# Start of a feed-forward / attention / feed-forward kernel: input loads cut into smaller pieces and reordered, the first expert's preparation re-sequenced

## The chip, the cores and the metric

One Trainium2 chip, all 8 cores in one launch. The metric is the device time in microseconds of the slowest core; the median of the runs is given. Each core takes half of the 128-token tiles of one of the four sequences (it stores 512 tokens, but computes the first feed-forward stage on all 1024, since attention needs all keys). Cores don't talk to each other; all read the same weights from memory.

## The reference, cut to what matters

```python
x = x + 0.5 * ffn(layernorm(x))      # stage 1: all 1024 tokens of the sequence on every core
x = x + attention(layernorm(x))      # 16 heads of 8, causal, relative factor on the scores
x = x + 0.5 * ffn(layernorm(x))      # stage 3: the 512 tokens that the core stores

def ffn(x):                          # all weights float32; 8 experts, two of them used per token
    h = x @ W_in + b_in              # 128 -> 128
    logits = h @ W_gate + b_gate     # 128 -> 8
    route = top-2 softmax weights of logits, zero for the other six experts
    mid = relu(einsum('nd,edh->neh', h, W1) + b1)      # 8 experts, 128 -> 512
    eout = einsum('neh,ehd->ned', mid, W2) + b2        # 512 -> 128
    return (sum over e of route[:, e] * eout[:, e]) @ W_out + b_out
```

## The kernel before, in words

Tokens stay in `X` (128 tokens on the partitions, 8 tiles of 128 features). The first stage works on two chunks (`c` = 0, 1) of 512 tokens and, in each, loops over the 8 experts (`e`). Float32 products are made of bf16 halves: a value `v` is split in `v_hi` = bf16(v) and `v_lo` = bf16(v - v_hi), and three bf16 matmuls (hi*hi, hi*lo, lo*hi) stand for one. The stage's parts, by the names in the code:

- Loads (SyncE's queue, in the order written): `X` of chunk 0, the constants `c1` (identity, the band's `shift`, the mask `neg`, small columns), the first parameters `par1` (`w_in`, `w_gate`, biases, `w_out`, `b2t`, `b_out`), the first piece of W1 and of W2 (two experts each; a "piece" is 512 KB), `X` of chunk 1, the second piece, `par2` (attention's weights), pieces three and four.
- `dve_layer_norm`: statistics, then a chain of small VectorE steps (an inverse root by three Newton rounds), then `xn`, four instructions. `pe_ffn_transposes` turns `xn` (L303), ScalarE copies it to `xnT` (L562), `pe_ffn_hidden` multiplies by `w_in` (L434), VectorE adds `b_in` into `h32` (L651), ScalarE makes `t_hi` (L567), VectorE `t_lo` (L657).
- `W2` is folded with `W_out`: `pe_fold(e)` (L336), ScalarE makes the high half with the factor 0.5 (`act_fold`, L343), VectorE the low half (`dve_fold`, L348). The biases are folded the same way (`pe_fold_bias`, L356; L361, L365, L369).
- `W1`'s high half is a copy by ScalarE, a piece (1024 columns) at a time (`act_w1_hi`, L316); GpSimd subtracts to get the low half, two instructions of 512 columns per piece (`pool_w1_lo`, L323). Both read SBUF only.
- `pe_ffn_gate` makes the logits (L443), VectorE adds `b_gate` (L663). `route_weights` (L671 to L703) is a chain of tiny VectorE steps, each waiting for the one before; the 12th (L690) releases ScalarE's exponential (`act_route_exp`, L573), which is needed for the rest of the chain.
- `up(c, e)`: for each of 4 slices `ht` three matmuls of 512 columns into PSUM bank `ht` (L489 to L491). ScalarE reads the bank twice: `mid32` (L616) and `mid_hi` (L619). VectorE makes `mid_lo` (L723, in `parts`; it reads `mid32` and `mid_hi`, both in SBUF). `down(c, e)`: 48 matmuls (L506 to L509), then VectorE adds the result, weighted by `route`, to `X` (L733).

Every engine runs its own list in the order written. In chunk 0 TensorE does `up(e)`, `down(e-1)`, `pe_fold(e+2)`. ScalarE does, ahead of expert 0, the second piece's W1 copy and fold 1, then the eight reads of `up(0)`, the bias half, the route's exponential; ahead of expert 1, the third piece's W1 copy and fold 2, then its eight reads. VectorE does 9 steps of the route chain, `dve_fold(1)`, then the four `mid_lo` of expert 0 with one route step behind each, `dve_fold(2)`, and so on. `mid32` is single buffered: a read L616 of expert e waits for the `mid_lo` of the same slice of expert e-1.

`pe_blank` issues matmuls on zeros whose result nobody reads: 36 at the start, 18 behind the hidden projection.

Of the kernel before, what the change touches and what calls it, by code (L numbers as in the profile page):

```python
# [14 lines left out]
F32 = mybir.dt.float32  # L15
BF16 = mybir.dt.bfloat16
I32 = mybir.dt.int32
ALU = mybir.AluOpType
# [3 lines left out]
P = 128  # L22
# [4 lines left out]
QS = TILES // 2  # L27
# [23 lines left out]
def columns(*widths):  # L51
    at, out = 0, {}
    for name, n in widths:
# [5 lines left out]
K1, K1_ALL = columns(("ident", P), ("shift", 320), ("neg", P), ("qlo", 1), ("klo", 1), ("klo0", 1), ("qbias", 1),  # L59
                     ("kbias", 1), ("pad", 1), ("order", EXPERTS), ("head", 4))  # L60
P1, P1_ALL = columns(("w_in", P), ("w_gate", EXPERTS), ("b_in", 1), ("b_gate", EXPERTS), ("b1", EXPERTS * HT),
                     ("w_out", P), ("b2t", PAIR), ("b_out", P))
P2, P2_ALL = columns(("bo", P), ("rel", CLIP + 1), ("wv", P),
# [26 lines left out]
def build(nc, x, k1, p1, p2, w1, w2, out):  # L90
    ctx = ExitStack()
    with ctx:
# [90 lines left out]
        s_k1, s_p1, s_p2 = sem("constants_loaded"), sem("first_parameters_loaded"), sem("parameters_loaded")  # L183
        s_st1 = [sem(f"w1_staged{k}") for k in range(PIECES)]
# [56 lines left out]
        BLANKS = (36, 18)  # L241
# [71 lines left out]

        def act_w1_hi(act, k):
            act.wait_ge(s_st1[k], 16)
            act.activation(weights[:, 0, piece(k)], stage[:, 0, piece(k)], ACT.Identity).then_inc(s_hi, 1)  # L316

        def pool_w1_lo(pool, k):

            pool.wait_ge(s_hi, k + 1)  # L320
            for half in range(2):
                cols = slice(k * PIECE + half * PIECE // 2, k * PIECE + (half + 1) * PIECE // 2)
                ins = pool.tensor_tensor(weights[:, 1, cols], stage[:, 0, cols], weights[:, 0, cols], ALU.subtract)  # L323
            ins.then_inc(s_lo, 1)
# [4 lines left out]
        def pe_fold(pe, e):  # L329

            b = fold_bank(e)
            if e % EPP == 0:
                pe.wait_ge(s_st2[e // EPP], 16)
# [18 lines left out]
        B2_BANK = 7  # L352

        def pe_fold_bias(pe):
            wait_bank(pe, B2_BANK)
# [92 lines left out]
        def ffn_pe(pe, n):  # L448
# [28 lines left out]
            def up(c, e):  # L477
                cols, width = tokens_of(n, c), width_of(n, c)
                if n == 1 and c == 0 and e % EPP == 0:
                    pe.wait_ge(s_lo, e // EPP + 1)  # L480
# [88 lines left out]

# [1035 lines left out]
```

## Time and profile before

| | us |
|---|---|
| median of 3 runs (lowest, highest) | 277.64 (276.64, 278.85) |
| the profiled execution's own time | 276.54 |
| its span, first to last instruction, slowest core (2) | 274.8 |
| spans of the eight cores | 272.9 to 274.8 |
| busy in the span: TensorE / VectorE / ScalarE / GpSimd | 252.7 / 228.3 / 200.0 / 83.7 |

All times in the rows are from the start of a core's span. The profiled execution's time is 1.7 us above its longest span; what lies between is start and end of the program. Unless another core is named, rows are of core 2.

### The profile page before, as it was taken

The page shows a single profiled execution, that of the slowest core. Times are in us where ns is not written, and L with a number is a line of the kernel's source. Part 1 is how long each engine was busy: PE and PEld are TensorE (multiplying, and loading weights), DVE is VectorE, ACT ScalarE, POOL GpSimd, SP SyncE. Part 2 cuts the span into 40 slices and gives each one's busy share as a digit, 9 for nine tenths or more (in the row PEclk, how much of TensorE's full clock was granted, in tenths as well). Part 3 has the DMA queues.
Part 4 walks back from the last instruction along what each step waited for, and adds up shares of the span by engine and source line. Part 5 has one row for each costly group of instructions (what it writes and reads, how often), then busy time and mean ns, then how long its engine had stood idle before and what let it go on. Part 6 is the DMA issues. An engine that isn't in the chain of part 4 may idle for free.

```text
span 274.8 us, 7747 instructions; the slowest of 8 cores (272.9 to 274.8 us)
## 1 busy us (share of the span) xinstructions
PE 252.7 (92%) x3014; PEld 190.1 (69%) x3040; DVE 228.3 (83%) x676; ACT 200.0 (73%) x376; POOL 83.7 (30%) x105
## 2 busy tenths in 40 slices
PE   8899899999999999997899798969999999999994
PEld 4576677776577766763567575746777769987893
DVE  3476999998789999998967879898778658877974
ACT  2378999887999889958486446445667788976980
POOL 6153003000014006435999624333346002200000
PEclk9999999999999999999999999999999999999999
DMA  7995000000000000000000000000000000000000
GB/s 142 242 342 178 4 1 2 2 0 2 1 2 0 4 2 0 4 0 2 0 4 2 1 2 4 0 2 2 1 2 2 2 4 2 0 4 19 2 2 19
DMA packets 3219, 6.94 MB, mean 25 GB/s; under 512 B 240, under 2 KB 1904, under 8 KB 3184
## 3 DMA queue, kind: packets, MB, share of 16 engines
q1 hardware_dynamic: 3184, 6.45, 8.3%
q8 instruction: 24, 0.39, 0.6%
q14 instruction: 11, 0.09, 0.1%
HBM read 6.19 MB, written 0.26 MB: 23 GB/s over the span
## 4 chain that ended last, share of the span: by engine, by line
PE 50%; DVE 26%; ACT 9%; issue 6%; DMA 5%; SPq 4%; DVEq 0%; ACTq 0%
DVE mid_lo L723 7%; PE PS L1288 7%; DMA stage_km<-w 5%; PE PS L1270 5%; PE PS L506 4%; PE PS L490 4%; PE PS L508 4%; PE PS L509 4%; ACT shared L616 4%; PE PS L491 4%; PE PS L489 3%; PE PS L1273 3%; DVE X L733 3%; PE PS L1234 3%; DVE shared L1403 2%
## 5 line engine op out<-in xcount | busy, mean ns | idle before, releaser
L616 ACT ACTIVATE shared<-PS,par 128x512 f32<-128x512 f32 (+1 forms) x128 | 73.0, 599 | 7.1 <-PE PS L491 4.9
L723 DVE TENSOR_TENSOR mid_lo<-shared,mid_hi 128x512 bf16<-128x512 f32 (+1 forms) x96 | 69.6, 732 | 9.9 <-ACT mid_hi L623 4.5
L1316 ACT ACTIVATE PT<-PS 128x512 f32<-128x512 f32 x80 | 45.1, 596 | 31.5 <-PE PS L1273 18.9
L506 PE MATMUL PS<-weights,mid_hi 128*128 128x128 bf16 x384 | 66.0, 219 | 0.8 <-DVE X L733 0.8
L508 PE MATMUL PS<-weights,mid_hi 128*128 128x128 bf16 x384 | 65.9, 219 | 0.0
L509 PE MATMUL PS<-weights,mid_lo 128*128 128x128 bf16 x384 | 65.9, 219 | 0.0
L619 ACT ACTIVATE mid_hi<-PS,par 128x512 bf16<-128x512 f32 x64 | 47.1, 736 | 0.0
L490 PE MATMUL PS<-t_lo,weights 128*128 128x512 bf16 (+1 forms) x128 | 41.7, 326 | 1.1 <-issue 0.5
L491 PE MATMUL PS<-t_hi,weights 128*128 128x512 bf16 (+1 forms) x128 | 41.7, 326 | 0.0
L489 PE MATMUL PS<-t_hi,weights 128*128 128x256 bf16 (+1 forms) x115 | 36.9, 321 | 3.8 <-ACT shared L616 1.9
L506 PEld LDWEIGHTS PS<-weights,mid_hi 128*128 128x128 bf16 x384 | 37.6, 98 | 3.1 <-DVE X L733 1.0
L508 PEld LDWEIGHTS PS<-weights,mid_hi 128*128 128x128 bf16 x384 | 37.6, 98 | 1.8
L509 PEld LDWEIGHTS PS<-weights,mid_lo 128*128 128x128 bf16 x384 | 37.6, 98 | 0.0
L733 DVE SCALAR_TENSOR_TENSOR X<-PS,route,X 128x128 f32<-128x128 f32 x96 | 27.6, 341 | 1.0 <-PE PS L509 0.9
L1403 DVE CUSTOM_DVE_ANT_0 shared<-PS,A 128x256 f32<-128x256 f32 x64 | 24.3, 418 | 1.9 <-PE PS L1237 1.6
L1288 PE MATMUL PS<-PT,vaug 128*32 128x128 f32 x640 | 25.7, 279 | 0.0
L1017 POOL TENSOR_TENSOR stage_km<-Kfull,c 128x512 bf16<-128x512 bf16 x12 | 14.6, 1248 | 28.9 <-DVE Kfull L1002 28.9
L489 PEld LDWEIGHTS PS<-t_hi,weights 128*128 128x128 bf16 x128 | 12.6, 98 | 15.1 <-ACT mid_hi L619 5.2
L1357 POOL TENSOR_TENSOR shared<-shared,nmr 128x1024 f32<-128x1024 f32 x12 | 22.7, 1892 | 0.9
L1395 DVE TENSOR_REDUCE mxp<-PS 128x2 f32<-128x1024 f32 x16 | 19.1, 1219 | 1.0 <-PE PS L1234 0.7
L1234 PE MATMUL PS<-stage_km,QF 128*128 128x256 bf16 (+1 forms) x56 | 16.4, 319 | 3.1 <-DVE mxp L1403 2.2
L1288 PEld LDWEIGHTS PS<-PT,vaug 128*32 128x32 f32 x640 | 15.0, 109 | 5.3 <-issue 1.8
(169 smaller groups left out, 464.1 us busy)
## 6 DMA issues: line engine op xcount, KB each, us to landing
stage_km<-w SPq DMA_DIRECT2D x8, 512.0 KB, 12.7
par<-p SPq DMA_DIRECT2D x1, 904.5 KB, 13.1
X<-x SPq DMA_DIRECT2D x2, 256.0 KB, 7.5
c<-k SPq DMA_DIRECT2D x1, 297.0 KB, 3.2
out<-X SPq DMA_DIRECT2D x2, 128.0 KB, 2.0
par<-p SPq DMA_DIRECT2D x1, 236.5 KB, 5.5
```

What stands on the lines that cost most here:

```text
L489: pe.matmul(bank[ht][:, 0:width], w_h, t_hi[:, cols], start=True, stop=False)
L490: pe.matmul(bank[ht][:, 0:width], w_h, t_lo[:, cols], start=False, stop=False)
L491: pe.matmul(bank[ht][:, 0:width], w_l, t_hi[:, cols], start=False, stop=True).then_inc(f["up_full"], 1)
L506: pe.matmul(o, m_h, w2_hi[:, e, ht, :], start=(ht == 0 and t == 0), stop=False, skip_group_check=True)
L508: pe.matmul(o, m_h, w2_lo[:, e, ht, :], start=False, stop=False, skip_group_check=True)
L509: ins = pe.matmul(o, m_l, w2_hi[:, e, ht, :], start=False, stop=(ht == HT - 1), skip_group_check=True)
L616: act.activation(units_of(n, c, q, ht, ht + 1)[:, 0, :], bank[ht][:, 0:width], ACT.Relu, bias=b1[:, HT * e + ht:HT * e + ht + 1]).then_inc ...
L619: act.activation(mid_of(mid_hi, n, q, ht, ht + 1)[:, 0, :], bank[ht][:, 0:width], ACT.Relu, bias=b1[:, HT * e + ht:HT * e + ht + 1]).then_ ...
L723: dve.tensor_tensor(lo, units, hi, ALU.subtract).then_inc(f["lo_dve"], 1)
L733: ins = dve.scalar_tensor_tensor(out=X[:, t0 + k, :], in0=bank[4 + e % 2][:, P * k:P * (k + 1)], scalar=route[:, t0 + k, e:e + 1], in1=X[: ...
L1288: ins = pe.matmul(bank[6][32 * j:32 * (j + 1), o], vaug[:, (1 - kt % 2) * QS + kt // 2, 4 * g + j, :], PT[:, i % RING, j, :], start=(kt == ...
L1316: act.activation(PT[:, i % RING, :, :], bank[4 + i % 2].rearrange("p (j q) -> p j q", j=4), ACT.Exp).then_inc(a["exp_done"], 1)
```

## The change: what it does

- Layout: `x` and the output are stored partition first, so a chunk of `X` is one run of 2 KB per partition (it was four of 512 B), and one stored half of the output is 1 KB runs (512 B before).
- Loads: `c1` and `par1` are cut in two (what the first steps use, and the rest). The first pieces of W1 and W2 are loaded an expert at a time (256 KB each), W2 ahead of W1. New order: `X` 0, `c1` first part, `par1` first part, `par1` rest (`w_out`, `b2t`, `b_out`), W2 expert 0, W1 expert 0, W2 expert 1, W1 expert 1, W1 and W2 piece 1, `X` 1, W1 and W2 piece 2, `c1` rest, `par2`, W1 and W2 piece 3. That is 17 loads for 11.
- TensorE's start: 26 blanks, bias fold, fold 0, transposes, 4 blanks, hidden, fold 1, 2 blanks, `up(0,0)`, and only then the gate. Before: 36 blanks, transposes, hidden, 18 blanks, fold 0, gate, fold 1, bias fold, `up(0,0)`.
- `t_hi` and `t_lo` of chunk 0 are made straight from PSUM (`b_in` added on the way); `h32` is made behind them.
- W1's halves are made an expert at a time for experts 0 and 1; expert 0's low half by VectorE, all others by GpSimd in single instructions of 512 columns (the same size as before).
- ScalarE copies W1's second piece behind the eight reads of `up(0,0)` (before: ahead of them). Fold 1 on ScalarE and VectorE comes ahead of expert 0's loop.
- VectorE does 8 route steps ahead of expert 0's `mid_lo` (before: 9), so the 12th step comes behind the fourth `mid_lo` (before: the third).

```diff
-        BLANKS = (36, 18)
+        BLANKS = (26, 4, 2)
...
+        def dve_w1_lo_first(dve):
+            dve.wait_ge(s_hi, 1)
+            dve.tensor_tensor(weights[:, 1, expert(0)], stage[:, 0, expert(0)], weights[:, 0, expert(0)],
+                              ALU.subtract).then_inc(s_lo_first, 1)
+
+        def pool_w1_lo(pool, e):
+
+            pool.wait_ge(s_hi, e + 1 if e < EPP else (e // EPP + 1) * EPP)
+            pool.tensor_tensor(weights[:, 1, expert(e)], stage[:, 0, expert(e)], weights[:, 0, expert(e)],
+                               ALU.subtract).then_inc(s_lo, 1)
...
                 pe_blank(pe, BLANKS[0])
+                pe_fold_bias(pe)
+                pe_fold(pe, 0)
                 pe.wait_ge(s_k1, 16)
+                pe_ffn_transposes(pe, n, 0)
+                pe_blank(pe, BLANKS[1])
                 pe.wait_ge(s_p1, 16)
-                pe_ffn_transposes(pe, n, 0)
                 pe_ffn_hidden(pe, n, 0)
-                pe_blank(pe, BLANKS[1])
-                pe_fold(pe, 0)
-                pe_ffn_gate(pe, n, 0)
                 pe_fold(pe, 1)
-                pe_fold_bias(pe)
+                pe_blank(pe, BLANKS[2])
             for c in range(CH):
                 for e in range(EXPERTS):
                     up(c, e)
+                    if (n, c, e) == (1, 0, 0):
+                        pe_ffn_gate(pe, n, 0)
...
+        def act_first_hidden_hi(act):
+
+            act.wait_ge(F[1]["h_full"], 1)
+            act.activation(t_hi[:, tokens_of(1, 0)], bank[INPUT_BANKS[1, 0][1]], ACT.Identity,
+                           bias=b_in).then_inc(F[1]["hi_ready"], 1)
...
                 act.activation(ident_bf[:], ident, ACT.Identity)
-                act.activation(neg_bf[:], neg, ACT.Identity).then_inc(s_bf, 1)
+                act_fold(act, 0)
+                act_ffn_transposed(act, n, 0)
+                act_w1_hi_of(act, 0)
                 act.wait_ge(s_p1, 16)
-                act_ffn_transposed(act, n, 0)
-                act_w1_hi(act, 0)
-                act_ffn_hidden_hi(act, n, 0)
-                act_fold(act, 0)
+                act_first_hidden_hi(act)
+                act_fold(act, 1)
+                act_w1_hi_of(act, 1)
...
                     if (n, c, e) == (1, 0, 0):
+                        act_w1_hi(act, 1)
                         act_fold_bias(act)
...
                 finish(dve_layer_norm(dve, *CHUNKS[n][0], f["xn_ready"]))
+                dve_fold(dve, 0)
+                dve_fold_bias(dve)
+                dve_w1_lo_first(dve)
+                dve_first_hidden_lo(dve)
                 dve_ffn_hidden(dve, n, 0)
-                dve_ffn_hidden_lo(dve, n, 0)
+                dve_fold(dve, 1)
                 dve_ffn_gate(dve, n, 0)
-                dve_fold(dve, 0)
...
-                            advance(small, STEPS_TO_EXP - 3)
+                            advance(small, STEPS_TO_EXP - 4)
...
             load_x(0)
-            sp.dma_start(c1[:], k1).then_inc(s_k1, 16)
-            sp.dma_start(par1[:], p1).then_inc(s_p1, 16)
-            load_experts(0)
+            sp.dma_start(c1[:, 0:K1_FIRST], k1[:, 0:K1_FIRST]).then_inc(s_k1, 16)
+            sp.dma_start(par1[:, 0:P1_FIRST], p1[:, 0:P1_FIRST]).then_inc(s_p1, 16)
+            sp.dma_start(par1[:, P1_FIRST:P1_ALL], p1[:, P1_FIRST:P1_ALL]).then_inc(s_fold_in, 16)
+            load_w2(expert(0), s_st2_first)
+            load_w1(expert(0), s_st1_first)
+            load_w2(expert(1), s_st2[0])
+            load_w1(expert(1), s_st1[0])
+            load_w1(piece(1), s_st1[1])
+            load_w2(piece(1), s_st2[1])
             load_x(1)
```

## Rows read from the trace of the kernel before

**Rows 1.** Busy time of each engine in one stretch (length, PE, PEld, DVE, ACT, POOL, clock, DMA)

```profile
32.00:40.00 8.00, 7.95 (x101) 6.57 (x100) 7.72 (x31) 8.00 (x15) 0.00 (x0) 1.00 0.01 3
```

**Rows 2.** Span and granted TensorE clock of three cores

```profile
core 1: 272.9 us, clock 1.000
core 2: 274.8 us, clock 1.000
core 3: 274.5 us, clock 0.994
```

**Rows 3.** Timeline of ScalarE, expert 1's first read: core 1, then core 3

```profile
23.88 0.68 ACT L616 ACTIVATE shared<-PS,par 128x512 f32<-128x512 f32 x1
...
24.28 0.68 ACT L616 ACTIVATE shared<-PS,par 128x512 f32<-128x512 f32 x1
```

**Rows 4.** Timeline of ScalarE, core 2 (start, duration, then idle before and releaser)

```profile
11.28 1.06 ACT L316 ACTIVATE weights<-stage_km 128x1024 bf16<-128x1024 f32 x1 [1.58 <-DMA stage_km<-w]
...
17.77 0.68 ACT L616 ACTIVATE shared<-PS,par 128x512 f32<-128x512 f32 x1
...
22.32 0.32 ACT L361 ACTIVATE b_hi<-b2o 40x128 bf16<-40x128 f32 x1
23.16 0.20 ACT L573 ACTIVATE rt<-rt 128x4 f32<-128x4 f32 x1 [0.51 <-DVE rt L690]
24.04 1.06 ACT L316 ACTIVATE weights<-stage_km 128x1024 bf16<-128x1024 f32 x1 [0.68 <-DMA stage_km<-w]
...
25.48 0.68 ACT L616 ACTIVATE shared<-PS,par 128x512 f32<-128x512 f32 x1
```

**Rows 5.** Timeline of VectorE, core 2

```profile
15.19 0.19 DVE L663 TENSOR_TENSOR logits<-PS,par 128x32 f32<-128x32 f32 x1 [1.07 <-PE PS L443]
...
16.73 0.17 DVE L671 TENSOR_REDUCE top<-logits 128x4 f32<-128x32 f32 x1
...
17.60 1.07 DVE L675 TENSOR_TENSOR oh<-c,rt 128x32 f32<-128x32 f32 x1
...
20.37 0.68 DVE L348 SCALAR_TENSOR_TENSOR weights<-PS,weights 128x512 bf16<-128x512 f32 x1
20.97 0.68 DVE L723 TENSOR_TENSOR mid_lo<-shared,mid_hi 128x512 bf16<-128x512 f32 x1
...
22.97 0.16 DVE L690 TENSOR_TENSOR rt<-top 128x4 f32<-128x4 f32 x1
...
26.78 1.23 DVE L723 TENSOR_TENSOR mid_lo<-shared,mid_hi 128x512 bf16<-128x512 f32 x1 [0.47 <-ACT mid_hi L619]
```

**Rows 6.** Timeline of GpSimd, core 2: the low halves of W1's second and third piece

```profile
17.46 2.27 POOL L323 TENSOR_TENSOR weights<-stage_km,weights 128x512 bf16<-128x512 f32 x2 [2.33 <-ACT weights L316]
25.18 2.28 POOL L323 TENSOR_TENSOR weights<-stage_km,weights 128x512 bf16<-128x512 f32 x2 [5.44 <-ACT weights L316]
```

**Rows 7.** Timeline of TensorE, core 2

```profile
1.16 7.24 PE L248 MATMUL PS<-route_pair 128*128 128x320 bf16 x36 [1.16 <-POOL route_pair L1524]
...
8.24 0.76 PE L303 MATMUL PS<-c,xn 128*128 128x128 f32 x4
9.75 1.13 PE L434 MATMUL PS<-xnT,par 128*128 128x512 f32 x2 [0.75 <-ACT xnT L562]
...
13.20 1.16 PE L336 MATMUL PS<-par,stage_km 128*128 128x128 f32 x8
14.19 0.96 PE L443 MATMUL PS<-par,h 128*128 128x8 f32 x8
...
16.64 0.38 PE L490 MATMUL PS<-t_lo,weights 128*128 128x512 bf16 x1 [0.16 <-issue]
```

**Rows 8.** Timeline of SyncE's queue, core 2: the issue of the third load

```profile
1.76 0.42 SPq L1509 DMA_DIRECT2D par<-p  x1
```

**Rows 9.** The page's DMA issues: KB each, median us from issue to landing

```profile
out<-X SPq DMA_DIRECT2D x2, 128.0 KB, 2.0
...
par<-p SPq DMA_DIRECT2D x1, 236.5 KB, 5.5
```

More of the change, by code:

```diff
@@ L56, in columns @@
     return out, at
-K1, K1_ALL = columns(("ident", P), ("shift", 320), ("neg", P), ("qlo", 1), ("klo", 1), ("klo0", 1), ("qbias", 1),
-                     ("kbias", 1), ("pad", 1), ("order", EXPERTS), ("head", 4))
+K1, K1_ALL = columns(("ident", P), ("qlo", 1), ("klo", 1), ("klo0", 1), ("qbias", 1),
+                     ("kbias", 1), ("pad", 1), ("order", EXPERTS), ("head", 4), ("shift", 320), ("neg", P))
 P1, P1_ALL = columns(("w_in", P), ("w_gate", EXPERTS), ("b_in", 1), ("b_gate", EXPERTS), ("b1", EXPERTS * HT),
                      ("w_out", P), ("b2t", PAIR), ("b_out", P))
+K1_FIRST, P1_FIRST = K1["shift"].start, P1["w_out"].start
 P2, P2_ALL = columns(("bo", P), ("rel", CLIP + 1), ("wv", P),
@@ L312, in piece, with expert, act_w1_hi_of @@
             return slice(k * PIECE, (k + 1) * PIECE)
+        def expert(e):
+            return slice(e * HID, (e + 1) * HID)
+        def act_w1_hi_of(act, e):
+            act.wait_ge(s_st1_first if e == 0 else s_st1[0], 16)
+            act.activation(weights[:, 0, expert(e)], stage[:, 0, expert(e)], ACT.Identity).then_inc(s_hi, 1)
         def act_w1_hi(act, k):
             act.wait_ge(s_st1[k], 16)
[L316 to L324, printed above, removed]
+            act.activation(weights[:, 0, piece(k)], stage[:, 0, piece(k)], ACT.Identity).then_inc(s_hi, EPP)
+        def dve_w1_lo_first(dve):
[6 more added lines that the diff above has]
+                               ALU.subtract).then_inc(s_lo, 1)
         def fold_bank(e):
@@ L478, in up @@
                 cols, width = tokens_of(n, c), width_of(n, c)
-                if n == 1 and c == 0 and e % EPP == 0:
-                    pe.wait_ge(s_lo, e // EPP + 1)
+                if n == 1 and c == 0:
+                    if e == 0:
+                        pe.wait_ge(s_lo_first, 1)
+                    else:
+                        pe.wait_ge(s_lo, e)
                 if e == 0:
@@ L658, in dve_ffn_hidden_lo, with dve_first_hidden_lo @@
                               ALU.subtract).then_inc(F[n]["lo_ready"], 1)
+        def dve_first_hidden_lo(dve):
+            dve.wait_ge(F[1]["hi_ready"], 1)
+            dve.scalar_tensor_tensor(out=t_lo[:, tokens_of(1, 0)], in0=bank[INPUT_BANKS[1, 0][1]], scalar=b_in,
+                                     in1=t_hi[:, tokens_of(1, 0)], op0=ALU.add,
+                                     op1=ALU.subtract).then_inc(F[1]["lo_ready"], 1)
         def dve_ffn_gate(dve, n, c):
@@ L831, in ffn_pool @@
             if n == 1:
-                for k in range(PIECES):
-                    pool_w1_lo(pool, k)
+                for e in range(1, EXPERTS):
+                    pool_w1_lo(pool, e)
                 for step in range(4):
@@ L1602 @@
         b, odd = divmod(core, 2)
-        out[b, odd::2] = r.results[core]["out_0"]
+        out[b, odd::2] = r.results[core]["out_0"].transpose(1, 0, 2)
     return out.reshape(BATCH, SEQ, P)
```

51 lines of the change are left out of this document (31 added, 20 removed).

## The prediction

> **What bounds the kernel now.** I read the busy time by stretch first, then spans and start times core by core, then the timelines of the first 35 us. From about 31 us on TensorE has no gaps: 7.95 us of work in 8 us [rows 1]. What the change touches lies ahead of that, so its worth is how much earlier that dense stretch begins. The mark I follow is the start of ScalarE's first read for expert 1; I call it A. Core 2 has A = 25.48 [rows 4]. From A on ScalarE paces TensorE (eight reads feed `up(0,2)`), and then TensorE runs dense.
>
> Does a later A reach the end? The cores of this run are the experiment. Core 1 has A = 23.88 and span 272.9, difference 249.0; core 2 has 25.48 and 274.8, difference 249.3 [rows 2, 3, 4]. The five cores at clock 1.000 or 0.999 all lie between 248.9 and 249.3. The three at 0.994 have about 250.1 (core 3: 274.5 - 24.28 = 250.2) [rows 2, 3]. So a microsecond at A is a microsecond at the end, and nothing behind A swallows it.
>
> What sets A? Counting back on core 2: ScalarE idles 0.51 until VectorE's 12th route step (L690, 22.97 to 23.13), does the exponential, idles 0.68 for the third piece of W1, copies it (the next start is 0.97 later), does fold 2 (0.47 to the next start), and A is there [rows 4, 5]. So two waits end last: the route chain, on all eight cores, and behind it the third piece, which costs up to these 0.68 and on four cores nothing. The route chain starts with the logits at 15.19 and is released by the gate on TensorE, which before stands ahead of `up(0,0)` [rows 5, 7]. The start of `up(0,0)`, call it U, is 16.43 (one matmul pitch of 0.22 ahead of the first complete row at 16.64) [rows 7]. It isn't what A waits for.
>
> **The change part by part.**
>
> *Loads.* I need the landing of expert 0's W2, the fifth load, with 824 KB in all in front of and within it. Before, the third load ends a sum of 789 KB and lands at 1.76 + 5.5 = 7.3 [rows 8, 9]. I take 7.3. Bounds: about 6, where the first bytes would come half as fast again as in that row; and 11.3, where the first piece of W1, a sum of 1301 KB, had landed on core 2 [rows 4]. x in 2 KB runs: 0 to 0.6 us earlier; I take 0.25, near the lower end since the third landing shows no such haste. The transposes, bound by `xn`, ended at 8.24 + 0.76 = 9.0 [rows 7]; by x alone they would now end at 8.7. The sum needs that only if the fold isn't later. The Trainium skill (DMA: Bandwidth & Descriptors, Bandwidth) says to batch transfers to 1 MiB and more, since small ones are far from the peak; that speaks against 256 KB pieces, and no row here has such a piece.
>
> *TensorE up to U.* 26 blanks instead of 36 end well before 7.3 (36 took 7.24 from 1.16) [rows 7], bias fold hidden ahead of the landing. Fold 0 is 0.99 (13.20 to the gate's start at 14.19), so it is done at 8.4 with sequencer time. The transposes behind it take 0.76 [rows 7] and end at 9.2. Here a new wait stands in front of them: whoever waits for W2's landing now holds x's path as well. The evacuation takes 0.65, hidden starts at 9.9 (before 9.75) and takes 1.13 [rows 7]. Then ScalarE's `t_hi` from PSUM, 0.6, and VectorE's `t_lo` from PSUM, 0.7 (the reads from PSUM of the same size: 0.58 to 0.69) [rows 5]. Removed from the path: `h32` in between (0.75), W1's copy of 1024 columns, 18 blanks (2.6), gate and fold 0 (2.0). Fold 1 (1.1) and two blanks (0.3) lie beside the halves. U = 11.05 + 0.65 + 0.7 = 12.4, against 16.43: four microseconds earlier.
>
> *From U to A.* This is where I think the gain goes. The gate now stands behind `up(0,0)`: 12 matmuls x 0.216 = 2.6, gate 0.96, so logits at U + 3.65 = 16.1. Before: 15.19. The head of the route chain is not earlier but 0.9 later, though U is 4 us earlier. Then, in order:
> - Logits to the first step: 1.54 before, since fold 0's low half (0.69) and the bias sum (with a 0.42 wait) lay between [rows 5]. Now both are done ahead: 0.22. Gain 1.3.
> - The 9 steps before took 20.37 - 16.73 = 3.64; nine at a pitch of 0.2 are 1.9, and the rest is blocked time: the step at 17.60 took 1.07 against 0.19, beside GpSimd's L323 at 17.46 to 19.73 [rows 5, 6]; the next did the same. Now 8 steps with GpSimd idle: 1.65. Gain 2.0.
> - Fold 1's low half (0.60 to the next start) [rows 5] is done ahead. Gain 0.6.
> - The parts of expert 0. Four `mid_lo` at a pitch of 0.6 with a step (0.1) between: the 12th step began 2.0 behind the first `mid_lo` (20.97 to 22.97); now it comes behind the fourth, 2.7. Loss 0.7.
> - And they are now beside GpSimd. ScalarE reads `up(0,0)` from U + 0.9 to U + 5.5 (8 x 0.57 = 4.55, 17.77 to 22.32) [rows 4], copies W1's second piece until U + 6.5, and GpSimd starts its two subtractions at U + 6.6. VectorE's first `mid_lo` starts at U + 5.5, so the third falls on GpSimd's first, the 11th step and the fourth on its second. A `mid_lo` beside L323 took 1.23 instead of 0.68: it began at 26.78 and ran only once GpSimd was done at 27.46 [rows 5, 6]. Here the third waits about 1.1 and the step behind it 1.1: loss 2.1.
>
> Sum: -(1.3 + 2.0 + 0.6) + 0.7 + 2.1 = -1.1 us in the chain, against +0.9 at its head. The 12th step ends at U + 10.6 = 23.0, before 23.13. The Trainium skill (SBUF — State Buffer, Who interferes with whom) has the same picture as a rule: a VectorE instruction with two SBUF inputs and a GpSimd instruction that reads SBUF exclude each other for whole instructions; the rows agree (1.07 for 0.19), and by it reductions pass, which moves the sum by 0.1 at most.
>
> Behind the exponential the copy of the third piece no longer waits: its sum of bytes falls from 4510 to 3384 KB, and it was on its way from 11.28 before. A = 23.0 + 0.1 + 0.1 + 0.97 + 0.47 = 24.6. Before: 23.9 to 25.5, mean 24.8. New on ScalarE: it idles from U + 6.8 to U + 10.6, 3.8 us, for the route chain; queued behind that wait are the third piece's copy, fold 2 and all reads of expert 1. TensorE has `up(0,1)` and `down(0,0)` to do meanwhile and waits too.
>
> *The rest.* `neg` converted at expert 3 (0.3 us of ScalarE, which by then has slack behind a dense TensorE) and `c1`'s rest, `par2`, last pieces, later in the queue but needed from 34 us on: nothing; if the cover were gone, the 0.3. The store in 1 KB runs: it took 2.0 to land [rows 9], half the runs, 0 to 0.3, I take 0.1.
>
> *Sum against the profiled execution* (276.54, span 274.8 on core 2, 1.7 outside). Cores at full clock: 24.6 + 249.1 = 273.7 to 274.0 with some scatter; those at 0.994: 24.6 + 250.1 = 274.7 where they had 274.5 to 274.7. Less 0.1 for the store: longest span 274.4, time 276.1 to 276.2, 0.4 below 276.54. The profiled execution is 1.1 below the median; off the median, 277.64 - 0.4 = 277.2.
>
> **The rivals.**
>
> *The collision with GpSimd doesn't bite* (VectorE's instructions slip in, or the copy of the second piece comes later than I think). For: in rows of before, no core shows four `mid_lo` beside two L323 in sequence, so I extrapolate. Against: 1.07 and 1.23. A falls by 2.1 to 22.5; then nothing else stops it, since `down(0,0)` can go by U + 7.2. Time 277.2 - 2.1 = 275.1; with U also 0.5 earlier, 274.6.
>
> *The small pieces come early.* If the fifth load lands by 6.8 the transposes wait only for x, end at 8.7, U = 11.9, A = 24.1, time 276.7. The Trainium skill (DMA: Bandwidth & Descriptors, Anatomy of one DMA) has about 2.0 us fixed plus bytes at 436 GB/s; an estimate from it is a landing near 6, which is this case; the rows have slower bytes (789 KB at 7.3).
>
> *Slower: W2's landing holds the transposes.* The fold stands in front of them on TensorE; from a landing at 7.3 on, each microsecond later is one at U, at A and at the end. For: behind the third load the bytes come slowly, 512 KB more took from 7.3 to 11.28 on core 2, and part of that pause may fall on this load; the slowest core counts [rows 4, 8, 9]. Against: up to the third load the landings are close together on all cores, and this load has hardly more bytes ahead of it. At 9.0: 278.9. It decides (over 1% slower) from 10.5.
>
> *It doesn't do what it says at all* (the routing is no bound, A follows U): then -4, 273.6. Against it stands ScalarE's wait for L690 on all cores.
>
> **How the numbers follow.** One per cent, 2.8 us, is about what a measurement of this kernel tells from no change. Forecast near 277.2 (276 to 278): 0.52. No collision: 0.18, half of it beyond 1%. Early pieces: 0.10. Late landing: 0.14, of which 0.06 beyond 1%. A follows U: 0.06. Faster by over 1%: 0.09 + 0.06 and a little for both first rivals together, 0.18; slower 0.07; within 0.75. The range runs from 274.6 (no collision and early) to 278.9 (landing at 9.0); a bit over 1 in 10 lies outside.
>
> **What would show it.** `up(0,0)` near 12.4. Logits near 16, behind the last matmul of L491. Two `mid_lo` or route steps of over 1 us, beside L323 at 19 to 21.3. ScalarE idle 3 to 4 us ahead of L573, released by L690. No wait for a load behind it. A between 24.1 and 25 on all cores. I am wrong if A is under 23.5 or over 26, if the transposes end behind 9.8, or if A moves and the spans don't follow at about 249 above it. A granted clock below 1.000 in 14 to 25 us, where TensorE now has gaps of over a microsecond, would add a loss that isn't in the sum.

## The result and the profile after

| | before | after |
|---|---|---|
| median, us (12 runs each, same chip) | 277.44 | 278.47 |
| lowest | 276.44 | 276.88 |
| the profiled execution's own time | 276.54 | 277.47 |
| its longest span | 274.8 | 275.7 (core 1) |

The ratio after/before is 1.0045, 95% interval 1.0024 to 1.0065: slower by 1.2 us, where 0.4 us faster was forecast. It lies inside the range and inside "within 1%", but on the other side. In some executions the cores of one pair or more ran at a granted clock of 0.93 or less and the kernel took 291 us and over (2 of 85 of the kernel before, 1 of 12 of the changed one, 4 of 12 of e2, 1 of 5 of e3, 10 of 14 of e8, 1 of 10 of e10, 3 of 4 of e12, all 6 of e9 and of e11): ratios, "excess" and the averages below leave these out, and with them one execution of e1 at 281.60 and one of e10 at 280.93; medians as given don't, and of e9 and e11 only cores 0, 1 and 4 to 7 are read.

Two cores of the profiled execution tell the story. First TensorE on core 3, the fastest (start, duration, then idle before and its releaser):

```profile
6.28 0.41 PE L374 MATMUL PS<-par 128*40 128x128 f32 x2
6.62 1.16 PE L353 MATMUL PS<-par,stage_km 128*128 128x128 f32 x8
7.72 1.01 PE L307 MATMUL PS<-c,xn 128*128 128x128 f32 x4
...
9.50 1.10 PE L452 MATMUL PS<-xnT,par 128*128 128x512 f32 x2 [0.23 <-ACT xnT L585]
...
12.32 0.38 PE L510 MATMUL PS<-t_hi,weights 128*128 128x512 bf16 x1 [0.56 <-DVE t_lo L696]
```

The same on core 1, the slowest:

```profile
7.42 0.41 PE L374 MATMUL PS<-par 128*40 128x128 f32 x2
8.73 1.16 PE L353 MATMUL PS<-par,stage_km 128*128 128x128 f32 x8 [0.91 <-DMA stage_km<-w]
9.73 0.60 PE L307 MATMUL PS<-c,xn 128*128 128x128 f32 x4
...
11.16 1.10 PE L452 MATMUL PS<-xnT,par 128*128 128x512 f32 x2 [0.29 <-ACT xnT L585]
...
13.98 0.38 PE L510 MATMUL PS<-t_hi,weights 128*128 128x512 bf16 x1 [0.56 <-DVE t_lo L696]
...
16.56 0.95 PE L461 MATMUL PS<-par,h 128*128 128x8 f32 x8
```

These answer to [rows 7]. On core 1 fold 0 (L353) waits for W2 of expert 0, and the transposes (L307) stand behind it: the two cores are 2.1 us apart in fold 0, 1.7 apart in U (12.32 and 13.98). Five of the eight cores wait so, for 0.26 to 1.38 us. Core 6 (fold 0 at 7.72) doesn't: there, as on core 1, the 26 blanks took 6.3 us where the other cores had 5.1 to 5.9.

```profile
1.16 6.33 PE L252 MATMUL PS<-route_pair 128*128 128x320 bf16 x26 [1.16 <-POOL route_pair L1576]
```

Over the eight cores fold 0 starts at 6.62 to 8.73 and U is 12.3 to 14.0. In the execution of before U lay between 16.4 and 17.0.

VectorE on core 1, from the logits on (answers to [rows 5]):

```profile
17.56 0.19 DVE L703 TENSOR_TENSOR logits<-PS,par 128x32 f32<-128x32 f32 x1 [2.47 <-PE PS L461]
17.78 0.19 DVE L711 TENSOR_REDUCE top<-logits 128x4 f32<-128x32 f32 x1
...
19.46 0.69 DVE L763 TENSOR_TENSOR mid_lo<-shared,mid_hi 128x512 bf16<-128x512 f32 x1
...
20.86 1.55 DVE L763 TENSOR_TENSOR mid_lo<-shared,mid_hi 128x512 bf16<-128x512 f32 x1
22.34 1.14 DVE L715 TENSOR_TENSOR oh<-c,rt 128x32 f32<-128x32 f32 x1
23.40 0.68 DVE L763 TENSOR_TENSOR mid_lo<-shared,mid_hi 128x512 bf16<-128x512 f32 x1
```

GpSimd beside it, to [rows 6]:

```profile
20.58 2.85 POOL L338 TENSOR_TENSOR weights<-stage_km,weights 128x512 bf16<-128x512 f32 x2 [5.05 <-ACT weights L328]
```

And ScalarE, to [rows 4]:

```profile
24.19 0.20 ACT L602 ACTIVATE rt<-rt 128x4 f32<-128x4 f32 x1 [3.52 <-DVE rt L730]
24.30 1.04 ACT L328 ACTIVATE weights<-stage_km 128x1024 bf16<-128x1024 f32 x1
25.25 0.58 ACT L360 ACTIVATE weights<-PS 128x512 bf16<-128x512 f32 x1
25.72 0.68 ACT L649 ACTIVATE shared<-PS,par 128x512 f32<-128x512 f32 x1
```

This is the forecast chain: `mid_lo` and a route step blocked (1.55 for 0.69, 1.14 for 0.19) while GpSimd subtracts, ScalarE idle 3.52 ahead of the exponential, no load waited for behind it. The last row is A. ScalarE's same row on core 3, and the spans (answers to [rows 2, 3]):

```profile
24.07 0.68 ACT L649 ACTIVATE shared<-PS,par 128x512 f32<-128x512 f32 x1
```

```profile
core 1: 275.7 us, clock 0.994
...
core 3: 273.1 us, clock 1.000
```

Span minus A is 249.0 (core 3) and 250.0 (core 1), as before. A is 24.66, 25.72, 24.77, 24.07, 24.39, 25.20, 24.71, 24.71 over the cores: mean 24.78, before 24.77. So the mean core gained nothing, as nearly forecast; and the slowest core sets the time. Over executions: in 29 of the kernel before (those beside e1 to e4) the longest span is on average 275.96, 1.46 above the median core's 274.50; in 11 of the changed kernel 276.65, 1.96 above 274.68, with one core up to 279. These two sets ran at different times; they show 0.7 us, 0.5 of it spread, where the comparison on one chip has 1.2. The split is rough: in the kernel before's other sets (23 beside e5 to e8, 12 beside e9 to e12, 7 beside e13 and e14) the longest span is 1.62, 1.11 and 1.74 above the median core.

### The profile page after: what moved, and what is told of

Read it like the earlier page. It is cut to its first block, busy times and chain, and to the rows that moved or that the text cites. A ratio compares the mean times of both kernels' runs of the same rounds, so it can differ in the third digit from the quotient of the medians.

```text
span 275.7 us, 7743 instructions; the slowest of 8 cores (273.1 to 275.7 us)
## 1 busy us (share of the span) xinstructions
PE 254.1 (92%) x3018; PEld 189.1 (69%) x3018; DVE 228.3 (83%) x677; ACT 200.2 (73%) x377; POOL 82.6 (30%) x104
## 2 busy tenths in 40 slices
DMA packets 2771, 6.94 MB, mean 25 GB/s; under 512 B 304, under 2 KB 1072, under 8 KB 2736
## 4 chain that ended last, share of the span: by engine, by line
PE 55%; DVE 26%; ACT 9%; issue 5%; DMA 2%; SPq 1%; DVEq 0%; ACTq 0%
DVE mid_lo L763 7%; PE PS L1331 7%; PE PS L510 5%; PE PS L1313 5%; PE PS L527 4%; PE PS L530 4%; PE PS L512 4%; PE PS L529 4%; PE PS L511 4%; PE PS L1316 4%; ACT shared L649 4%; PE PS L1277 3%; DVE X L773 3%; ACT mid_hi L652 2%; DMA stage_km<-w 2%
## 5 line engine op out<-in xcount | busy, mean ns | idle before, releaser
L510 PE MATMUL PS<-t_hi,weights 128*128 128x512 bf16 (+1 forms) x128 | 41.8, 327 | 5.2 <-ACT mid_hi L652 2.4
L512 PE MATMUL PS<-t_hi,weights 128*128 128x512 bf16 (+1 forms) x128 | 41.7, 326 | 0.0
L1446 DVE CUSTOM_DVE_ANT_0 shared<-PS,A 128x256 f32<-128x256 f32 x64 | 24.3, 418 | 1.9 <-PE PS L1280 1.6
L1277 PE MATMUL PS<-stage_km,QF 128*128 128x256 bf16 (+1 forms) x64 | 18.6, 334 | 1.7 <-DVE mxp L1446 1.7
## 6 DMA issues: line engine op xcount, KB each, us to landing
par<-p SPq DMA_DIRECT2D x1, 88.5 KB, 3.1
```

The source lines that it names most:

```text
L510: pe.matmul(bank[ht][:, 0:width], w_h, t_hi[:, cols], start=True, stop=False)
L512: pe.matmul(bank[ht][:, 0:width], w_l, t_hi[:, cols], start=False, stop=True).then_inc(f["up_full"], 1)
```

## The experiments

Edits are against the changed kernel where nothing else is said. "Excess" is slowest minus median core, mean over the executions. Ratios are to the kernel before on the same chip.

**e1, GpSimd's pair later.** Is the collision a cost, and does A's gain reach the end?

```diff
+                    if e == EPP:
+                        pool.wait_ge(F[1]["rt_d"], 1)
```

> The changed kernel with one wait added: GpSimd begins the low halves of W1's second piece (experts 2 and 3) only when the 12th route step (the one that releases the exponential) is done. Theory route chain with collision: the two instructions over 1.1 us among expert 0's mid_lo go back to 0.68 and 0.19, ScalarE's idle time ahead of the exponential falls from 3.52 to about 1.5 us, A (expert 1's first read) lies at U + 9.7 instead of U + 11.7, and the time falls by about 2.0 us (0.7%) against the changed kernel. Theory late landing alone: same A distance shrinks, but the slowest core's lateness stays, so the time falls by as much, 2.0, and the spread of the slowest core stays. Theory that the loss is clock (cores at 0.988 to 0.994 more often): no change beyond 0.5 us, since TensorE's work is the same.

Measured: 278.01, ratio 1.0023 (1.0001 to 1.0045). All four `mid_lo` take 0.68, ScalarE idles 1.69 instead of 3.52, A = U + 9.9 instead of U + 11.7. But span minus A is 250.0 (251.0 at 0.994), one more. VectorE on core 5 where it is lost:

```profile
39.11 1.44 DVE L283 TENSOR_SCALAR xn<-X,mv,rstd 128x128 f32<-128x128 f32 x2
40.47 1.66 DVE L763 TENSOR_TENSOR mid_lo<-shared,mid_hi 128x512 bf16<-128x512 f32 x1
```

ScalarE and GpSimd there:

```profile
42.16 0.69 ACT L649 ACTIVATE shared<-PS,par 128x512 f32<-128x512 f32 x1 [1.36 <-DVE mid_lo L763]
```

```profile
39.24 2.34 POOL L338 TENSOR_TENSOR weights<-stage_km,weights 128x512 bf16<-128x512 f32 x2 [12.72 <-ACT weights L328]
```

The pair of the fourth piece now falls on a `mid_lo` for which ScalarE waits, on all eight cores, 1.36 to 1.43 us where the changed kernel has 0.31 to 0.34. Of 1.8 us won at A, 1.0 goes in this collision. Excess 2.15, median core 274.25: the spread stays.

**e2, x first; e3, x first and GpSimd's pair later.** Is it fold 0's place ahead of the transposes?

```diff
-                pe_fold_bias(pe)
-                pe_fold(pe, 0)
+                pe_blank(pe, 6)
                 pe.wait_ge(s_k1, 16)
                 pe_ffn_transposes(pe, n, 0)
-                pe_blank(pe, BLANKS[1])
+                pe_fold_bias(pe)
                 pe.wait_ge(s_p1, 16)
                 pe_ffn_hidden(pe, n, 0)
+                pe_fold(pe, 0)
                 pe_fold(pe, 1)
```

(TensorE's part; the same order on ScalarE and VectorE. The 4 blanks that stood behind the transposes and two more are issued ahead of them. e3 has e1's wait besides.)

> The changed kernel with x's path ahead of the folds on all three engines (transposes, bias fold, hidden, then fold 0 and fold 1; 32 blanks at the start and no others), so nothing of x's path waits for the load of W2. Theory late landing: transposes end near 9.0 on all cores, hidden ends near 10.9, fold 0 and 1 end near 13.0, U is 13.0 to 13.3 on every core instead of 12.1 to 14.0, the mean of A stays, the slowest core's A falls from 25.7 to about 25.0, and the times over 279 us disappear: median 0.5 to 1 us under the changed kernel. Theory that A is set by the route chain whatever U is: same mean. Theory clock: no change, high times stay.

> Both edits of the two runs before. If landing and collision are separate causes they add: A near 22.9 on all cores, 2.0 us for the collision and 0.5 to 1 for the landing, so about 2.5 to 3 us under the changed kernel and 1.5 to 2 under the one before. If they share their time, the sum is smaller than the parts.

Measured: e2 278.62, ratio 1.0013 (0.9997 to 1.0028); e3 276.8, ratio 0.9966 (0.9953 to 0.9978). In e2 the transposes end at 8.7 to 9.3 on all cores, but on core 1 ScalarE's copy of expert 0's W1, which stands ahead of `t_hi`, waits for the sixth load:

```profile
12.50 0.63 ACT L324 ACTIVATE weights<-stage_km 128x512 bf16<-128x512 f32 x1 [3.15 <-DMA stage_km<-w]
```

U on that core is 14.67 and A 28.09 where the others have 24.2 to 25.4. The wait went from one load to the next (excess 1.85). In e3 A is 22.4 to 24.0 and the excess 1.26: GpSimd's wait alone took 0.0022 off the changed kernel's ratio, the order alone 0.0032, both together 0.0079 (the last from four executions).

**e4, gate first.** The gate ahead of `up(0,0)` again. Is its new place the loss?

```diff
+                pe_ffn_gate(pe, n, 0)
             for c in range(CH):
...
-                    if (n, c, e) == (1, 0, 0):
-                        pe_ffn_gate(pe, n, 0)
```

> The changed kernel with the gate back ahead of up(0,0), all else kept. Theory route chain: U moves back by about 1.7 us (it now waits for h32 and the gate), but the logits come about 1.8 us earlier, and the four mid_lo end before GpSimd's low halves of the second piece begin, so that the collision is gone too: A about 2.5 us earlier, time 2 to 2.5 us lower. Theory that U is what counts: 1.7 us higher.

Measured: 277.98, ratio 1.0019 (0.9993 to 1.0045). The collision is gone, ScalarE doesn't idle, A is 22.2 to 24.3 on seven cores and the median core is 1.1 us faster than in the changed kernel (273.6 for 274.7). Span minus A is 250.0 or 250.9, one more than in the changed kernel, as in e1. Core 6 takes the rest back; its fold 0 waits for the load, its A is 26.49, its span 277.4, and the excess of the kernel is 2.82:

```profile
10.74 1.16 PE L353 MATMUL PS<-par,stage_km 128*128 128x128 f32 x8 [3.42 <-DMA stage_km<-w]
```

**e5, the kernel before once more**, for its spread.

> The kernel before, for a second look at its landings. If small pieces are what makes single cores late, all eight cores here have U within 1 us of each other again (16.4 to 17.0 in the first look), since 18 blanks and two folds cover the loads; the only wait for a load behind U is the third piece of W1, under 1 us. If lateness is in the chip and not in the order, one core or more has U over 18.

Measured: 276.78, spans 273.6 to 275.0, U 16.2 to 18.05. Two cores, 3 and 7, wait 0.79 and 1.45 us for W2's piece ahead of fold 0: so before has the late landing too (the second case of the expectation: U over 18 on core 7), but fold 0 stands there at 13 us, and 3 of the 16 cores of the two profiles wait, for 1.45 at most.

**e6, loads only.** The kernel before with the new layout, pieces and order of loads. The engines' lists are as before, but for the mask `neg`, converted at expert 3 as in the changed kernel. (The edit is against the kernel before, and cut.)

```diff
-            load_experts(0)
...
+            load_w2(expert(0), s_st2[0])
+            load_w1(expert(0), s_st1[0])
```

> The kernel before with the loads, their order and both layouts of the changed kernel, and none of its new order of work (the mask is converted at expert 3, as in the changed kernel, since its constants now load late). Theory of the prediction: the wait for the third piece goes, A is 0 to 0.7 earlier, the route chain stays, so 0.3 to 0.5 us faster than the kernel before. Theory that the small pieces themselves cost: over 0.5 us slower than before. Theory late landing in the changed kernel: its lateness comes from the place of the wait and not from the loads, so the spread of cores here is as in the kernel before (slowest core 1.5 us above the median core).

Measured: 277.21, ratio 0.9975 (0.9951 to 0.9999). Its median core is 273.64 where the kernel before beside it has 274.51, and the excess is 1.69 beside 1.62. So the loads by themselves help a little and leave the spread as it was; what makes the change slower is what it puts behind them.

**e7, whole piece.** The changed kernel with the first pieces of W1 and W2 in one load of 512 KB each, W2 first. Is the landing the bound, by its bytes?

```diff
-            load_w2(expert(0), s_st2_first)
-            load_w1(expert(0), s_st1_first)
-            load_w2(expert(1), s_st2[0])
-            load_w1(expert(1), s_st1[0])
+            load_w2(piece(0), s_st2[0])
+            load_w1(piece(0), s_st1[0])
```

> The changed kernel with W2 and W1 of the first two experts loaded as pieces of 512 KB again (W2 first), all else kept. Fold 0 then waits for 1080 KB instead of 824: if landings go by bytes, fold 0 starts about 1 to 1.5 us later than in the changed kernel (near 9.2 on a middle core), U, A and the time follow 1 to 1, so about 1.2 us over the changed kernel. If small pieces are slow, it is no later, and the time the same or lower.

Measured: 281.36, ratio 1.0126 (1.0086 to 1.0167); by the two ratios that is 2.2 us over the changed kernel, nearly twice the 1.2 that I had put down. Fold 0 starts at 7.9 to 11.6, A is 24.9 to 30.3 and the excess 3.05. On core 3:

```profile
11.61 1.88 PE L353 MATMUL PS<-par,stage_km 128*128 128x128 f32 x8 [3.13 <-DMA stage_km<-w]
```

The Trainium skill (DMA: Bandwidth & Descriptors, Bandwidth) says to batch transfers to 1 MiB and more to come near the peak rate; by that alone 512 KB pieces would be the better ones. Here the first use waits for all bytes of its piece, and the measurement decides for 256 KB.

**e8 and e12, x free and GpSimd's pair later.** As e3, and also the W1 halves of expert 0 behind `t_hi` and `t_lo`, so that on x's path nothing waits for weights before `up(0,0)`. e12 is the same kernel again.

```diff
-                act_w1_hi_of(act, 0)
                 act.wait_ge(s_p1, 16)
                 act_first_hidden_hi(act)
+                act_w1_hi_of(act, 0)
                 act_fold(act, 0)
```

(ScalarE's part, against e3; on VectorE the low half goes behind `t_lo` and `h32` in the same way.)

> The run with x's path first and GpSimd later, and on ScalarE and VectorE also W1's halves of expert 0 behind t_hi and t_lo, so that no load of a weight other than the first parameters stands in front of t_hi and t_lo. Theory late landing: the slowest core comes closer to the median core (1.0 us instead of 1.3), time equal or up to 0.5 us below that run. Theory that it is enough to have the transposes first: no difference, or slower, since W1's halves now end later and U may follow them.

> The kernel of x's work ahead of the folds and GpSimd's pair later once more, beside the other three. Theory: ratio 0.993 to 0.998 as before (0.9949 in the earlier call, 0.9903 to 0.9994), slowest minus median core under 1.0 (0.59 in four executions). Rival (the small spread of that run was luck of four executions): slowest minus median 1.3 or more, ratio 0.997 to 1.000.

Measured: medians 292.99 (e8) and 293.13 (e12). e8 has ratio 0.9949 (0.9903 to 0.9994) from four executions of its 14, at 276.3 to 277.0, excess 0.59; e12 has one of four at 276.64, which gives no ratio, excess 0.55. U is 13.5 to 14.1 and A 23.4 to 24.0 on all 16 cores of the two profiles; fold 0 waits for its load on one of them, for 0.20. Span minus A is 250.0 or 251.0, as in e1, and the median core (274.16) is where e1 has it (274.25): what goes is the spread, 2.15 to 0.59.

**e9, x free.** e8 without the edit to GpSimd.

> Changed kernel with the transposes, the bias fold, the first hidden layer and the halves of x ahead of folds 0 and 1 and of the W1 halves of expert 0, on every engine; GpSimd's W1 pair stays where it is, so the collision with it stays. Theory (each core's span is A + 249 to 250, A = U + 11.7 with the collision, and what made the change slower is that fold 0's landing sets U apart on the cores): U 13.5 to 14.1 on every core, ScalarE idles 3.5 ahead of the exponential, A 25.2 to 25.8 on all, slowest core minus median core under 1.0 (1.96 in the changed kernel), slowest span 275.3 to 275.8: a ratio to the kernel before of 0.998 to 1.001. Rival (the spread comes from elsewhere and later than A): slowest minus median about 2, ratio 1.003 to 1.006.

Measured: 295.43, no ratio. On the six cores ScalarE idles 3.43 to 3.52, U is 13.5 to 14.3, A 25.2 to 26.0, span minus A 249.1 to 250.0, the longest of their spans 276.0. U and A are as expected within 0.2, so with the collision left in, the order alone doesn't move A ahead of the changed kernel's. The excess of the whole kernel isn't measured.

**e10, exponential later.** It goes behind the first slice's two reads of expert 1. Does removing ScalarE's idle time help?

```diff
+                        if (n, c, e, k) == (1, 0, 1, 0):
+                            act_route_exp(act, 1, 0)
...
-                    if (n, c, e) == (1, 0, 0):
-                        act_route_exp(act, 1, 0)
```

> Changed kernel with the exponential moved behind the first reads of expert 1 on ScalarE, so ScalarE doesn't idle 3.5 us ahead of it; GpSimd's pair stays. Theory (ScalarE's start of expert 1 sets the span, VectorE gives back a part once it has no slack): A = U + 8.2, so 20.8 to 22.2; VectorE, which idles 1.7 + 0.5 us between the twelfth step and expert 1's residuals, is then 2.2 us from being the bound, so 2 to 2.5 of the 3.5 us come through: span minus A 250 to 251.5, slowest span 274.2 to 275, ratio 0.994 to 0.998, and slowest minus median stays at 2 as in the changed kernel since the landing still sets U. Rival (VectorE already bounds the stretch to 48 us): all is given back, ratio 1.002 to 1.006. Second rival (all comes through): span minus A 249 to 250, slowest 273, ratio 0.990.

Measured: 279.23, ratio 1.0052 (1.002 to 1.0084). A = U + 8 as expected, but the exponential waits 1.9 to 2.9 us at its new place too, and span minus A is 251.3 to 253.0. Compared with cores that have the same clock late in the run (see the next section), 2.2 to 3.6 of the 3.7 us that A gains on U are given back, 3.0 and more on the four cores where the exponential waits 2.8 to 2.9. The median core is 0.8 us faster than in the changed kernel (273.9), but the excess is 3.17. So the ratio is that of the rival, and both the time given back and the spread have a part in it. This execution shows the spread best. Spans:

```profile
core 4: 272.9 us, clock 0.994
...
core 6: 273.3 us, clock 0.994
core 7: 277.5 us, clock 0.987
```

Fold 0 on core 6, then on core 7 (TensorE's timeline of each), and what the DMA engines of each had moved by 10 us:

```profile
6.58 1.16 PE L353 MATMUL PS<-par,stage_km 128*128 128x128 f32 x8
```

```profile
10.58 1.62 PE L353 MATMUL PS<-par,stage_km 128*128 128x128 f32 x8 [3.31 <-DMA stage_km<-w]
```

```profile
DMA packets 1163, 1.76 MB, mean 176 GB/s; under 512 B 120, under 2 KB 504, under 8 KB 1163
```

```profile
DMA packets 980, 1.34 MB, mean 134 GB/s; under 512 B 102, under 2 KB 486, under 8 KB 980
```

The two cores are 4.0 us apart at fold 0, 4.3 at U and 4.2 in span. Not all of that is the landing. Core 6 waits for x instead (its transposes end at 8.73), and on core 7, where TensorE had stood still for 3.31 us, the granted clock then falls from 1.00 to 0.50, the lower of its two levels (1.2 GHz for 2.4 GHz):

```profile
10.00:12.00 2.00, 1.42 (x9) 1.42 (x10) 0.00 (x0) 0.00 (x0) 0.00 (x0) 0.78 0.90 207
12.00:14.00 2.00, 2.00 (x10) 1.44 (x10) 0.88 (x2) 1.51 (x3) 0.00 (x0) 0.50 0.99 366
```

The four late cores all have this fall, and U comes 6.4 to 6.5 us behind fold 0 on them, where it is 5.2 on the early cores 1 and 4. Cores 0 to 7 start fold 0 at 9.68, 7.09, 6.86, 9.81, 7.47, 9.87, 6.58, 10.58: in each of the pairs 0-1, 2-3, 4-5, 6-7 one is early and one late.

**e11, all three edits** (x free, GpSimd's pair later, exponential later).

> All three edits: x's work ahead of the folds, exponential behind expert 1's first reads, GpSimd's pair behind the route. Theory (A sets the span; spread gone; no idle ahead of the exponential): U 13.5 to 14.1, A = U + 8.2 = 21.7 to 22.3 on every core, span minus A 250 to 252 (VectorE's queue from the twelfth step on moves up with A, as it idles 1.7 us before the fold's residual in the run with GpSimd's pair later), slowest minus median under 1.0, slowest span 272 to 274: ratio 0.985 to 0.993. Rival (VectorE between experts 4 and 5 is the bound by then and gives back what A gains): span as of the kernel without the moved exponential, ratio 0.995.

Measured: 293.21, no ratio. On the six cores A is 21.5 to 21.9, span minus A 251.3 to 252.3, spans 272.8 to 274.1. e12's A is 1.9 later, and its span minus A at the same clock 1.3 less. That lies between the theory and the rival, nearer the rival: of the 1.9 us that A gains beyond e12, 1.3 are given back.

**e13 and e14, the rest held back.** SyncE issues nothing behind W2 of expert 0 until that has landed; e14 has GpSimd's pair later besides. Is the landing late for the bytes queued behind it?

```diff
             load_w2(expert(0), s_st2_first)
+            sp.wait_ge(s_st2_first, 16)
             load_w1(expert(0), s_st1_first)
```

> Changed kernel, but SyncE issues W1 of expert 0 and all that follows only once W2 of expert 0 has landed. Theory (the two cores of a pair share what the memory gives, 3.4 MB by 10 us, and one of them is served behind; the pieces queued behind W2 of expert 0 take that share): with only 0.82 MB a core in flight the pair's 1.65 MB are in by about 7 to 8 on both; fold 0 starts at 6.6 to 7.8 on every core, U 12.3 to 13.2, where the changed kernel had 12.3 to 14.0 (and 17.0 in the worst core seen); W1 of expert 0 is issued some 4 us later, at 7 to 7.5, lands at about 10 to 11, and ScalarE, which wants it at 10.5 to 11, loses 0 to 1 us; A 24.1 to 25.5, slowest minus median core 1.0 to 1.3 against 1.96, ratio to the kernel before 0.998 to 1.002. Rival (the landing is late for a reason of its own, not for what is queued behind): fold 0 still starts at up to 8.7 to 10.6 on one or more cores, W1 comes later still, ratio 1.006 to 1.015.

> The same hold, and GpSimd's W1 pair behind the twelfth step of the route. Theory (pair's share): as the hold alone, with A = U + 9.8, 22.2 to 23.2 on every core if W1 of expert 0 is there in time, span minus A 250 to 251, slowest span 273.5 to 274.7, ratio 0.993 to 0.998, slowest minus median under 1.3. Rival (landing late for its own reason, or the later loads now late for experts 1 and 2): ratio 1.000 to 1.010, with a DMA wait on ScalarE or TensorE ahead of expert 1.

Measured: ratios 1.0116 (1.0088 to 1.0145) and 1.0087 (1.0053 to 1.012). The first half of the theory holds on all 16 cores: fold 0 starts at 6.76 to 7.87 (e13) and 6.94 to 8.20 (e14), where unheld its latest start was 8.73 (the changed kernel), 9.83 (e1), 10.74 (e4) and 10.58 (e10). The median core starts it where it did (7.6 and 7.7 for 7.7); what the hold removes is the late ones. Core 3 of e13, TensorE:

```profile
7.57 1.16 PE L353 MATMUL PS<-par,stage_km 128*128 128x128 f32 x8 [0.50 <-DMA stage_km<-w]
```

The second half fails. W1 of expert 0, issued only at 7.54, comes late, and the path waits there instead. ScalarE on the same core, its span 278.5:

```profile
14.10 0.63 ACT L324 ACTIVATE weights<-stage_km 128x512 bf16<-128x512 f32 x1 [4.13 <-DMA stage_km<-w]
```

Here the wait was sized at 0 to 1 us and is up to 4.1 (4.3 in e14). And the pieces behind come late too. Core 6 of e13 has fold 0 at 7.78 and A at 24.84, but a span of 278.1, 253.3 above A; TensorE waits there ahead of the third fold:

```profile
20.88 2.08 PE L353 MATMUL PS<-par,stage_km 128*128 128x128 f32 x8 [4.31 <-DMA stage_km<-w]
```

The excess is 3.70 in e13 and 4.05 in e14.

## Why the prediction missed

*What bounds it; A and the spans.* Right. TensorE stays dense from 31 us (8.00 in 8 us, below), and span minus A is 249 or 250 in the changed kernel. It is a rule for this order of work only: with GpSimd's pair later (e1, e3, e8, e12) or the gate first (e4) it is 1.0 more, whatever A is (22.2 to 26.5), and with the exponential moved 2.2 to 3.6 more (e10; 2.3 in e11). So "nothing behind A swallows it", read off cores that all had the same order of work, didn't hold once an edit changed the order.

```profile
14.00:25.00 11.00, 10.04 (x89) 7.00 (x90) 7.41 (x19) 6.95 (x13) 4.01 (x3) 1.00 0.90 283
32.00:40.00 8.00, 8.00 (x103) 6.58 (x101) 7.73 (x31) 8.00 (x17) 0.00 (x0) 1.00 0.01 3
```

(Core 1 of the changed kernel, columns as in [rows 1].) The clock stayed at 1.00 in 14 to 25 us, so the feared loss there didn't come. The two values 249 and 250 differ by one fall of the granted clock that lies far behind the change: cores at 0.994 have it at 0.50 for some 3 us between 182 and 188 us, and cores at 1.000 don't. Core 1 of the changed kernel, then core 3:

```profile
183.00:187.00 4.00, 3.23 (x31) 2.01 (x31) 3.52 (x17) 1.09 (x2) 0.17 (x1) 0.63 0.01 4
```

```profile
183.00:187.00 4.00, 3.50 (x57) 2.33 (x56) 3.86 (x14) 2.38 (x5) 1.58 (x4) 1.00 0.01 4
```

The kernel before has the same fall on its cores 3, 4 and 7. About half the cores of either kernel are at 0.994 or less in an execution (0.57 of the changed kernel's, 0.51 to 0.59 of the kernel before's), so this fall isn't what makes the change slower, but it is a part of every excess.

*Loads: W2's landing taken at 7.3.* This is the step that failed. It was taken as one number for all cores, from the landing of the third load, 7.3 [rows 8, 9], with the argument that up to there the cores are close together. The fifth load isn't: fold 0 starts at 6.6 to 8.7 in the profiled execution and at up to 10.7 in e4 and e10, and since fold 0 stands ahead of the transposes, this is U. On core 1 the transposes end at 10.33, behind the 9.8 that I had named as a sign of being wrong. The rival "W2's landing holds the transposes" named the mechanism and its price of 1 to 1 (in e10 the clock took 1.2 us on top); what I got wrong was its weight, 0.14, and the comparison: I set a mean A against the slowest core of before. Shown by e4 and e10 (the late cores have the wait and the long span), by e7 (more bytes to wait for, 3.6 us slower than before), and by e8 against e1, which differ in the order alone, but for two blanks (no weights ahead of x's path: excess 0.59 for 2.15, longest span on average 1.38 under that of the kernel before on the same chip, where e1's is 0.45 over it). The 26 blanks, which I had end well before 7.3, ended at 7.5 on cores 1 and 6. And the five loads are 822 KB by their rows (256, 73, 88.5, 148 and 256), not 824, which changes nothing.

*TensorE up to U.* Mis-sized too, by 0.4: from fold 0's start to U it takes 5.2 to 5.9 us, 5.4 on average, not 5.0. `t_hi` and `t_lo` from PSUM took 0.69 and 0.75, not 0.6 and 0.7; from the end of the hidden matmuls to `t_hi` it is 0.10, from `t_hi` to `t_lo` 0.03, from `t_lo` to U 0.15 (core 1). On cores 3 and 4, whose fold 0 came first, the transposes then waited for x.

*From U to A.* Logits at U + 3.6 (3.65 forecast), eight steps without a blocked one, two of the next blocked: 0.87 and 0.95, in all 1.8 for the 2.1 put down. Idle ahead of the exponential 3.52 (3.8). A = U + 11.7 (12.2). That this term was put 0.5 too long nearly hid that U was forecast 0.6 too early (12.4 against a mean of 13.0; 0.25 of it the mean landing), so mean A came out at 24.78 against 24.6. That near hit is luck: two errors of opposite sign.

*The sum.* The longest span was to be 274.4, from A = 24.6 at 0.994. With core 1's 25.72 the same rule gives 275.7, which is its span. The error of 1.3 us is 1.1 of A on the slowest core and 0.2 that the forecast lost itself: its own rule gave 274.6 for a core at 0.994 with the store's 0.1 taken off. The store isn't told apart.

*The rivals.* No collision: wrong, it bites, and its removal (e1) is worth 1.8 at A but 0.8 at the end, where the rival had 2.1 at both. Early pieces: true of cores 3 and 4 (fold 0 at 6.62 and 6.77, A 24.07 and 24.39), which decide nothing when the slowest core counts. A follows U: wrong, ScalarE idles 3.5 us for the route chain on every core.

*What stays open.* Why one of two cores is served behind the other, why the 26 blanks take a microsecond more on some cores, and what beyond the landing makes the 1.2 us on one chip out of the 0.7 between the sets. e3, e6 and e8 come out below the kernel before, with ratios of 0.9966, 0.9975 and 0.9949, the first and the last from four executions each; how e3 and e8 fare over all their executions isn't settled.

## What to carry to other kernels

Ask of every load that is moved to the head of a critical path not when it lands but when it lands on the worst core, and put work that waits for weights behind all work that waits for x alone. What is won by taking one collision of VectorE and GpSimd away can be lost at the next one: here 1.0 of 1.8 us, some 18 us later. Look for the following pair before counting the gain. Read marks (here U and A) on all cores, and compare slowest with slowest.

## What the runs showed of the hardware

What the two cores of a pair (0-1, 2-3, 4-5, 6-7) get from memory in the first 10 us is divided between them, and unevenly. By 10 us cores 2 and 3 of the changed kernel had moved (the first line is core 2, the second core 3):

```profile
DMA packets 1036, 1.47 MB, mean 147 GB/s; under 512 B 105, under 2 KB 489, under 8 KB 1036
```

```profile
DMA packets 1232, 1.96 MB, mean 196 GB/s; under 512 B 128, under 2 KB 512, under 8 KB 1232
```

Read so for every core of eleven profiled executions (before, after, e1, e2, e4 to e7, e9, e10, e12), the better-served core of a pair has 1.90 MB on average and the other 1.42, the sum being 2.8 to 3.7. Taken as deviations from the mean of their execution, the two partners correlate at -0.84 (44 pairs), and cores 1-2, 3-4, 5-6, 7-0, which aren't partners, at -0.07; with e3, e8 and e11 added it is -0.87 and -0.06. In after, e1, e4, e7 and e10 the core with more bytes started fold 0 first in all 20 pairs, in one of them by 0.01 us. Which core is the early one changes from run to run. The Trainium skill (HBM Reference, Specifications (TRN2)) says that the two cores of a pair share the bandwidth of one memory, each with about half when both stream; the sharing agrees with these rows, the even halves do not in the first 10 us (1.34 and 1.76 MB on cores 7 and 6 of e10).

`mid_lo` and the route steps of VectorE, which read two inputs from SBUF, and GpSimd's subtraction, which does too, block one another: 1.55 and 1.14 at 21 us in the changed kernel, 1.66 at 40 us in e1 (and 1.44 for two `xn`, which took 0.59 at 42 us), GpSimd's own pair 2.85 instead of the 2.3 it took at 25 and 39 us. Not every instruction is held: the fold's low half (L365), which reads one input from PSUM and one from SBUF, takes its usual 0.68 in the middle of a subtraction (core 1 of the changed kernel):

```profile
14.41 0.68 DVE L365 SCALAR_TENSOR_TENSOR weights<-PS,weights 128x512 bf16<-128x512 f32 x1
```

```profile
14.38 1.16 POOL L338 TENSOR_TENSOR weights<-stage_km,weights 128x512 bf16<-128x512 f32 x1 [8.98 <-ACT weights L324]
```

A wait for a load can be followed by a fall of TensorE's clock as well: in e10 the four cores whose fold 0 had waited 1.84 to 3.31 us fell to 0.50 for some 3 us. It isn't bound to follow: fold 0 of core 1 of e1 waited 2.60 us and that of core 6 of e7 2.96, and their clock stayed at 1.00 there.
